# Per-tile comparisons with a scalar column, attention probabilities read from PSUM, and destination one-hots made by VectorE, in a graph network kernel

## The edit

- Three comparisons that were one broadcast `tensor_tensor` for four tiles become four `tensor_scalar` each, one per tile, with the tile's number as a scalar column: the bins one-hot of the slots stage (now against float32 columns, still bfloat16 in and out), the slot one-hot of the sums stage, and the one-hot of the collection stage.
- In the sums stage, which streams the scattered rows, the destination one-hot and the gather index move from ScalarE to VectorE. The one-hot was |iota - column| per tile and then relu(1 - that) for the quad; it becomes four comparisons. Its buffer `dist` goes.
- In the attention stage the transposed probabilities stay in PSUM, in two buffers instead of one; the ScalarE copy to SBUF goes, and the message product reads PSUM.

```diff
--- before.py
+++ after.py
@@ -629,9 +629,9 @@
 
 def bins_hot(dve, sh, cols, to, it, d, k):
 
-    return dve.tensor_tensor(to, sh.bins_b[:, None, :].to_broadcast([P, QUAD, HALVES]),
-                             cols.bin_b[:, quad_tiles(it, d, k), None].to_broadcast([P, QUAD, HALVES]),
-                             ALU.is_equal)
+    for u in range(QUAD):
+        ins = dve.tensor_scalar(to[:, u], sh.bins_b[:], cols.bin[:, quad_tile(it, d, k, u)], None, ALU.is_equal)
+    return ins
 
 
 def stage_places(nc, sh, cols, x, x_win):
@@ -1238,21 +1237,6 @@
 
         @block.scalar
         def _(act):
-            def index(it, d, k):
-                wait(act, gathered[k], it.before(d, 16 * QUAD))
-                act.activation(gat_idx[:, k, :], sh.src_cols[:, quad_tiles(it, d, k)], ACT.Copy).then_inc(idx_set[k], 1)
-
-            def spread(it, d, k):
-
-                wait(act, *freed(hot_set, k, 1, it, d))
-                for u in range(QUAD):
-                    ins = act.activation(dist[:, u, :], sh.iota[:], ACT.Abs, scale=-1.0,
-                                         bias=sh.rel_cols[:, quad_tile(it, d, k, u)])
-                ins.then_inc(dist_set[k], 1)
-                wait(act, dist_set[k], it.after(d))
-                wait(act, *freed(summed, k, 2, it, d))
-                act.activation(hot[:, k % 2], dist[:], ACT.Relu, scale=-1.0, bias=ones[:, 0:1]).then_inc(hot_set[k], 1)
-
             def keep(it, h):
                 at = slot_tiles(it, 0, h)
                 wait(act, slots_in[h], it.after(0, 16))
@@ -1290,9 +1274,6 @@
 
             def turns(it, bp, sums, last):
                 for k in range(SLOTS):
-                    if sums:
-                        go_ahead(it, last, k, index, 3)
-                        go_ahead(it, last, k, spread, 2)
                     if sums and k % 2:
                         keep(it, k // 2)
                     if bp and k == 0:
@@ -1307,10 +1288,8 @@
                         at_block(bp, turned_out)
                         at_block(bp, normed_out, -2)
             act.wait_ge(ready, 3)
-            start_ahead(act, index, 3)
-            start_ahead(act, spread, 2)
             act.wait_ge(made, n_made)
-            run_blocks(act, turns, dict(dmas=(0, 1), several=((16 * QUAD, 0), (16 * QUAD, 1))),
+            run_blocks(act, turns, dict(dmas=(1,)),
                            counts=(-3, -2, -1, 1), dmas=(-3,), several=((48, -3),))
 
         @block.vector
@@ -1319,6 +1298,18 @@
             dve.memset(xs[:, :, :, D:D + 1], 1.0).then_inc(ready, 1)
             dve.memset(ones[:], 1.0).then_inc(ready, 1)
 
+            def index(it, d, k):
+                wait(dve, gathered[k], it.before(d, 16 * QUAD))
+                dve.tensor_scalar(gat_idx[:, k, :], sh.src_cols[:, quad_tiles(it, d, k)], 0.0, None, ALU.max)\
+                    .then_inc(idx_set[k], 1)
+
+            def spread(it, d, k):
+                wait(dve, *freed(summed, k, 2, it, d))
+                for u in range(QUAD):
+                    ins = dve.tensor_scalar(hot[:, k % 2, u], sh.iota[:], sh.rel_cols[:, quad_tile(it, d, k, u)], None,
+                                            ALU.is_equal)
+                ins.then_inc(hot_set[k], 1)
+
             def add_low(it, k, low):
                 wait(dve, summed[k], it.after())
                 wait(dve, *freed(low_added, k, 1, it))
@@ -1334,10 +1325,10 @@
                 if k % 2 == 0:
                     wait(dve, slots_in[k // 2], it.after(d, 16))
                 wait(dve, slot_summed[k], it.before(d))
-                u = k % 2 * QUAD
-                dve.tensor_tensor(slot_hot[:, k], sh.iota[:, None, :].to_broadcast([P, QUAD, P]),
-                                  slots[:, k // 2, u:u + QUAD, D + 1:D + 2].to_broadcast([P, QUAD, P]),
-                                  ALU.is_equal).then_inc(slot_hot_set[k], 1)
+                for u in range(QUAD):
+                    ins = dve.tensor_scalar(slot_hot[:, k, u], sh.iota[:], slots[:, k // 2, k % 2 * QUAD + u, D + 1:D + 2],
+                                            None, ALU.is_equal)
+                ins.then_inc(slot_hot_set[k], 1)
 
             def slot_add_low(it, k, low):
                 wait(dve, slot_summed[k], it.after())
@@ -1371,6 +1362,7 @@
                 for k in range(SLOTS):
                     if sums:
                         go_ahead(it, last, k, slot_spread, 2)
+                        go_ahead(it, last, k, index, 3)
                         slot_add_low(it, k, places[2 * k])
                     if bp and k == 0:
                         wait(dve, sum_added[SLOTS - 1], it.before() if sums else TURNS)
@@ -1380,6 +1372,7 @@
                         add_low(it, k, windows[2 * k])
                         slot_add_high(it, k, places[2 * k + 1])
                         add_high(it, k, windows[2 * k + 1])
+                        go_ahead(it, last, k, spread, 2)
                     if bp and k == 1:
                         at_block(bp, lambda it, d: norm1.moments(dve, it, d), -1)
                         at_block(bp, lambda it, d: norm2.rescale(dve, it, d), -2)
@@ -1388,6 +1381,8 @@
             dve.memset(in_sum, 0.0).then_inc(zeroed, 1)
             dve.memset(out_sum, 0.0).then_inc(zeroed, 1)
             dve.wait_ge(zeroed, 2)
+            start_ahead(dve, index, 3)
+            start_ahead(dve, spread, 2)
             start_ahead(dve, slot_spread, 2)
             dve.wait_ge(weights, n_weights)
             dve.memset(eps[:], EPS).then_inc(made, 1)
@@ -1405,7 +1400,7 @@
             dve.wait_ge(bias_sum, 1)
             dve.tensor_scalar(b_qkv[:, 0, :], b_qkv[:, 0, :], HEAD_D ** -0.5, None, ALU.mult).then_inc(made, 1)
             dve.wait_ge(made, n_made)
-            run_blocks(dve, turns, dict(dmas=(0, 1, 2)), counts=(-3, -2, -1, 1), dmas=(-1,))
+            run_blocks(dve, turns, dict(dmas=(0, 1, 2), several=((16 * QUAD, 0), (16 * QUAD, 1))), counts=(-3, -2, -1, 1), dmas=(-1,))
 
 
 NODE_S = 7
@@ -1707,12 +1702,11 @@
         totals = sc.sb("totals", [P, WIDTH])
         inverse = sc.sb("inverse", [P, P])
         prob_t = sc.sb("prob_t", [P, P])
-        probs = sc.sb("probs", [P, 2, CHUNKS, HEADS])
 
         kv_ps = [sc.ps(f"kv_ps{i}", (P, QUAD, 2 * D)) for i in range(2)]
         turn_ps = sc.ps("turn_ps", (P, 3 * P))
         mask_ps = sc.ps("mask_ps", (P, 2, WIDTH))
-        back_ps = sc.ps("back_ps", (P, P))
+        back_ps = [sc.ps(f"back_ps{i}", (P, CHUNKS, HEADS)) for i in range(2)]
 
         ready, numbered, issued = (sc.sem(n) for n in ("ready", "numbered", "issued"))
         (idx_set, gathered, rel_in, win_in, curv_in, hot_set, expanded, vd_out, prod_set, dot_set, score_set, weighed,
@@ -1878,11 +1871,6 @@
                 wait(act, shift_set[g], it.after(d))
                 wait(act, *freed(prob_set, g, 1, it, d))
                 act.activation(weight[:, 0:WIDTH - 1], shifted[:, 0:WIDTH - 1], ACT.Exp).then_inc(exped[g], 1)
-
-            def probs_out(it, d, g):
-                wait(act, back_turned[g], it.after(d))
-                wait(act, weighed[4 * g + 3], it.before(d))
-                act.activation(probs[:, g].rearrange("p t h -> p (t h)"), back_ps[:], ACT.Copy).then_inc(probs_set[g], 1)
 
             act.wait_ge(ready, 3)
 
@@ -1900,8 +1888,6 @@
                         at_group(it, g, rows_out, -1)
                     if k % 4 == 2:
                         at_group(it, g, exps, -1)
-                    if k % 4 == 3:
-                        at_group(it, g, probs_out, -1)
             run_octs(act, turns, counts=(-1, 1, 2))
 
         @block.vector
@@ -1947,12 +1933,12 @@
 
             def weigh(it, d, k):
                 g, u = k // 4, k % 4
-                wait(dve, probs_set[g], it.after(d))
+                wait(dve, back_turned[g], it.after(d))
                 wait(dve, vd_out[k], it.after(d))
                 wait(dve, *freed(stored, k, 4, it, d, 16))
                 dve.tensor_tensor(message[:, k % 4].rearrange("p u (h c) -> p u h c", c=HEAD_D),
                                   vd[:, k].rearrange("p u (h c) -> p u h c", c=HEAD_D),
-                                  probs[:, g, u * QUAD:(u + 1) * QUAD, :, None].to_broadcast([P, QUAD, HEADS, HEAD_D]),
+                                  back_ps[g][:, u * QUAD:(u + 1) * QUAD, :, None].to_broadcast([P, QUAD, HEADS, HEAD_D]),
                                   ALU.mult).then_inc(weighed[k], 1)
 
             last = WIDTH - 1
@@ -2224,9 +2210,10 @@
 
             def spread(it, d, k):
                 wait(dve, summed[k], it.before(d))
-                dve.tensor_tensor(hot[:, k], sh.iota[:, None, :].to_broadcast([P, QUAD, P]),
-                                  sh.slot_low[:, quad_tiles(it, d, k), None].to_broadcast([P, QUAD, P]),
-                                  ALU.is_equal).then_inc(hot_set[k], 1)
+                for u in range(QUAD):
+                    ins = dve.tensor_scalar(hot[:, k, u], sh.iota[:], sh.slot_low[:, quad_tile(it, d, k, u)], None,
```

(16 more changed lines are left out.)

## What the kernel has to compute

```python
agg_s2d = mean over edges of x[src], by dst        # 128 columns
agg_d2s = mean over edges of x[dst], by src
x = layernorm(x + x @ W_self + b_self + 0.5 * (agg_s2d @ W_s2d + b_s2d) + 0.5 * (agg_d2s @ W_d2s + b_d2s))
q = layernorm(x, g1, be1) @ Wq + bq                # k, v alike; 8 heads of 16
scores = sum(q[src] * k[dst], per head) / 4 + edge_attr @ Wc + bc
p = exp(scores - segment_max(scores, dst)[dst])
probs = p / segment_sum(p, dst)[dst]
out = zeros.at[src].add(probs * v[dst]) @ Wo + bo
x = layernorm(x + out + ffn(layernorm(x + out)))   # shortened
```

## Baseline

| stage, window us | PE | VectorE | ScalarE | GpSimd | TensorE clock | DMA share |
|---|---|---|---|---|---|---|
| slots, 130 to 2390 | 1799.10 | 1773.43 | 289.19 | 1737.81 | 0.75 | 0.46 |
| sums, 2480 to 4630 | 1452.97 | 950.78 | 1049.03 | 1600.04 | 0.83 | 0.46 |
| attention, 4630 to 6780 | 1201.57 | 1499.97 | 351.44 | 1623.12 | 0.77 | 0.61 |
| collection, 6780 to 8890 | 1164.39 | 848.59 | 212.41 | 1576.33 | 0.59 | 0.22 |

### Profiler output for the unedited kernel

How to read it: one execution, slowest core, us unless ns; L and a number is a source line. 1 busy time by engine, 2 the same in 40 slices (tenths; PEclk the granted TensorE clock), 3 DMA queues, 4 the chain that set the end, 5 groups by cost and what they waited for, 6 DMA issues and landing times. The chain is left out here.

```text
span 8893.6 us, 133168 instructions
## 1 busy us (share of the span) xinstructions
PE 5698.4 (64%) x28447; PEld 4741.2 (53%) x28448; DVE 5220.4 (59%) x15352; ACT 1935.8 (22%) x6350; POOL 6595.4 (74%) x6669
## 2 busy tenths in 40 slices
PE   5877788888556666766765555555553555555555
PEld 4666666666455555555544344434443455555555
DVE  8777777777634444444447767777674344444443
ACT  0111111111145555555521111111110011111111
POOL 3777777777677777777757777777776777777776
PEclk6777777777678888888877877778775565656665
DMA  6444444444344444444446666666663222222221
GB/s 143 125 125 127 127 126 126 125 127 126 101 109 128 126 126 128 128 128 125 127 114 157 158 156 156 155 158 157 157 156 82 56 58 58 58 58 58 58 58 51
DMA packets 1162030, 1028.13 MB, mean 116 GB/s; under 512 B 292755, under 2 KB 1002087, under 8 KB 1161975
## 3 DMA queue, kind: packets, MB, share of 16 engines
q1 hardware_dynamic: 948983, 587.50, 25.9%
q0 software_dynamic: 212992, 440.04, 18.5%
HBM read 751.47 MB, written 275.46 MB: 115 GB/s over the span
## 5 line engine op out<-in xcount | busy, mean ns | idle before, releaser
L862 POOL DMA_INDIRECT slot_tab<-p_rows,p_slot_idx x1664 | 1737.8, 1044 | 523.5 <-issue 434.7
L1792 POOL DMA_INDIRECT b_qs<-q_tab,b_gat_idx x1664 | 1637.7, 984 | 512.1 <-issue 448.0
L1161 POOL DMA_INDIRECT a_xs<-x,a_gat_idx x1664 | 1614.6, 970 | 534.7 <-issue 487.6
L2110 POOL DMA_INDIRECT d_rows<-messages,d_idx x1664 | 1600.3, 962 | 532.0 <-issue 476.0
L2131 PE MATMUL d_sum_ps<-d_rows,d_hot 128*128 128x128 f32 x3328 | 765.2, 404 | 855.8 <-issue 579.9
L1810 PE MATMUL b_kv_ps<-b_win,b_hot_t 128*128 128x256 f32 x3328 | 1101.6, 500 | 145.0 <-DVE b_hot_t L1923 135.7
L2131 PEld LDWEIGHTS d_sum_ps<-d_rows,d_hot 128*128 128x128 f32 x3328 | 678.0, 302 | 934.7 <-issue 636.2
L1810 PEld LDWEIGHTS b_kv_ps<-b_win,b_hot_t 128*128 128x128 f32 x3328 | 843.9, 262 | 354.8 <-DVE b_hot_t L1923 159.3
L1181 PE MATMUL a_sum_ps<-a_xs,a_hot 128*128 128x132 f32 x3328 | 610.3, 340 | 494.6 <-issue 455.9
L1181 PEld LDWEIGHTS a_sum_ps<-a_xs,a_hot 128*128 128x128 f32 x3328 | 540.2, 243 | 589.0 <-issue 523.8
L1338 DVE TENSOR_TENSOR a_slot_hot<-bins,a_slots 128x512 f32<-128x512 f32 x416 | 289.1, 695 | 777.6 <-DMA a_slots<-slot_tab 427.4
(11 more groups left out here) (248 smaller groups left out, 9837.2 us busy)
## 6 DMA issues: line engine op xcount, KB each, us to landing
a_slots<-slot_tab SPq DMA_DIRECT2D x208, 528.0 KB
p_attr_t<-edge_attr SPq DMA_DIRECT2D x416, 256.0 KB, 2.8
messages<-b_message SPq DMA_DIRECT2D x416, 256.0 KB, 2.5
p_rel<-rel_rows SPq DMA_DIRECT2D x416, 128.0 KB, 3.5
b_rel<-rel_rows SPq DMA_DIRECT2D x416, 128.0 KB, 4.0
b_win<-kv_win SPq DMA_DIRECT2D x416, 128.0 KB, 3.9
slot_tab<-p_rows,p_slot_idx POOLq DMA_INDIRECT x1664
a_xs<-x,a_gat_idx POOLq DMA_INDIRECT x1664
```

Source lines behind the costliest of these rows:

```text
L862: pool.indirect_dma_start(sh.slot_tab, bass.IndirectOffsetOnAxis(ap=slot_idx[:, k, u:u + 1], axis=0), rows[:, k, u, :], None).then_inc(sca ...
L1161: pool.indirect_dma_start(xs[:, k, u, 0:D], None, x, bass.IndirectOffsetOnAxis(ap=gat_idx[:, k, u:u + 1], axis=0)).then_inc(gathered[k], 16)
L1792: pool.indirect_dma_start(qs[:, k % 4, u, :], None, sh.q_tab, bass.IndirectOffsetOnAxis(ap=gat_idx[:, k % 4, u:u + 1], axis=0)).then_inc(g ...
L2110: pool.indirect_dma_start(rows[:, k, u, :], None, sh.messages, bass.IndirectOffsetOnAxis(ap=idx[:, k, u:u + 1], axis=0)).then_inc(gathered ...
```

## On the chip

Run time went down by 1.7%.

The changed kernel takes 8730.44 us (median of 4 runs, 8724.39 to 8732.97), against 8885.04 us before: a ratio of 0.9825, 95% interval 0.9808 to 0.9842: a fall of 1.75%, clear of the noise. The span of the profiled execution is 8729.0 us, 164.6 us under the 8893.6 us before.

The account below looks back on a forecast made before the run. GpSimd's indirect DMAs were taken to set the time. Slots -70, attention -50, collection -15 and sums -15 us sum to -150, some 8735 us, leaned down to 8725 us, range 8640 to 8860.

Parts of the forecast that it names:

- the forecast side: Whole kernel: the changed kernel was predicted to be faster, chance 0.85, against same 0.08 and slower 0.07.
- the four stage terms: Predicted changes per edge stage: slots -70, attention -50, collection -15 and sums -15 us, sum -150.
- GpSimd bounds every stage: All four edge stages: GpSimd's indirect DMAs run back to back, 1664 per stage, with about 0.31 us of issue between.
- Slots, forecast -70 us: Slots stage: cutting the 969 ns bins comparison removes 89 us of waiting; short comparisons give some back, leaving -70 us.
- the square of its length: Slots stage: waiting shared out by squares of instruction length, giving the bins comparison about 57%, 89 us.
- Attention, forecast -50 us: Attention stage: the message product loses its second SBUF input, saving 50 of 57 us of waiting.
- Collection, forecast -15 us: Collection stage: removing the long two-input operations behind most of its 20 us of waiting saves 15 us.
- Sums, forecast -15 us: Sums stage: one long comparison goes, but eight short ones and the index arrive on VectorE; net -15 us.
- VectorE has room: Sums stage: VectorE can take 1.6 us more per quad, about 650 us on 951 of 2150.
- The strongest way to the other side, 8950 us: Many short comparisons hold GpSimd up successively; 40 ns more per DMA in one stage is 67 us; slower, chance 0.07.

## Looking back

### Why the prediction was right

The predicted time was 8725 us; 8730 was measured, in the range and on the forecast side. Two of the four stage terms were too small and one had the wrong sign, and these nearly cancel: that the total came within 6 us is luck.

**The main cause.** GpSimd's indirect DMAs, back to back in all four edge stages, set the time, and long VectorE instructions with two SBUF inputs made some of those DMAs longer. The largest was the bins comparison of 128x784 and 969 ns: with this comparison alone cut into four comparisons with a scalar column, the old kernel went from 8886.29 to 8782.42 us, and the mean DMA of the slots stage from 1044 to 984 ns. In the trace a DMA that starts inside such an instruction is lengthened (up to 1.47 us inside a 0.69 us comparison, the less the later it starts), and one whose start lies before it mostly is not. The Trainium skill, "SBUF — State Buffer", section "Who interferes with whom", says that a VectorE instruction with two SBUF inputs contends with a GpSimd instruction that reads SBUF. The traces agree: with the second input in PSUM the message product, still 680 ns long, no longer lengthened the gathers, and a 0.96 us product of the slots stage with one input in PSUM did not either.

**GpSimd bounds every stage: right.** Its idle time per stage, 512 to 535 us, was 0.31 to 0.32 us per DMA before and stayed so in three stages; only its busy time fell there, and the span followed.

**Slots, forecast -70 us: the DMAs' span fell by 99.** The forecast gave the bins comparison 57% of the lengthening, 89 us, by the square of its length, and let the short comparisons give some back. Both made the gain too small; this is the term that was mis-sized. Before, the DMAs exceeded their median of 962 ns by 137 us in all (the forecast, which counted from 950 ns, had 156), and 108 of these belong to DMAs that start inside the bins comparison, 20 to those inside the four picks of 420 ns, 9 to those inside a 128x512 comparison with a scalar column. After, 44 us are left: 23, 18, and 2 for the new short comparisons. So the short comparisons themselves give back almost nothing, but some DMAs that they spare now start inside the other two. The square of the whole length fails because not the whole of an instruction hurts: the longest DMA lies 0.76 us over the median for a 969 ns instruction, 0.52 for 695 ns and 0.20 for 423 ns, so some 0.17 to 0.22 us of each cost nothing. When four short comparisons kept two SBUF inputs (359 ns each), they cost 14 ns per DMA more than with a scalar column, against 56 for the 969 ns instruction (the excess of the mean over the median fell from 82 to 26 ns); squares of the whole length would give 31. With 0.17 us taken off each length, 4 x (0.36 - 0.17)² over (0.97 - 0.17)² times 56 ns gives 13, an estimate from those numbers.

**Attention, forecast -50 us: 51 us by the DMAs' span.** With the probabilities copied to SBUF again the stage took 43 us more and the mean gather 979 in place of 954 ns, while GpSimd's idle time did not move. The other 8 us are within what the stage differs by between profiles of the same code (13 us with the bins comparison alone changed).

**Collection, forecast -15 us: -23.** The mean fell from 962 to 948 ns. This part was not run alone; in the kernel with only the bins comparison changed the stage, with its old code, was 9.5 us shorter as well, so the forecast size is not refuted.

**Sums, forecast -15 us: +14 with its start.** This is the step that failed. The slot one-hot did bring its share, 970 to 949 ns per DMA, 35 us; with it changed and the rest of the stage as before, the stage's DMAs span 2097.8 us instead of 2135.7. But "VectorE has room" was argued by the busy share: VectorE's busy time rose from about 964 to 1381 us in a stage of 2122, which is less than the forecast 650 us more, and still the kernel with the one-hots and the index moved is 50 us slower than the one without. With both back on ScalarE it takes 8680.58 us. Eleven of the 50 are the start of the stage (39.6 us of waiting for the first index, behind two memsets of 10.8 us each, in place of 12.7 and 15.7), 36 are 69 indices that came 0.5 us late, 3 are longer DMAs. VectorE begins each turn of four quads with about 4.3 us in which it waits for nothing that the profile shows, and the first index of a turn lies behind them. Neither taking the first indices past the memsets (8724.05 us) nor making the index ahead of the slot one-hot (8731.74 us) changed this: the late indices stayed when the index was the very first instruction after the 4.4 us. ScalarE has such holes of some 4.4 us too, but it had made its index 8 us or more ahead of the DMA (median), and VectorE 4.1 us or less at the head of a turn.

**The late indices go with TensorE's clock.** They were seen only where the granted clock was low. In a profile with the index on VectorE and a clock of 0.83 over the sums stage no index was late, and the stage with its start took 18 us more than with the index on ScalarE (2129.8 against 2111.5 us: 11 of the start, 7 of longer DMAs), where that of the changed kernel took 51 more. At 0.75, throughout the stage of the changed kernel, 69 were. One profile, that with the probabilities back in SBUF, has both: none at 0.83 in the first 900 us, 42 at 0.75 in the rest, and the clock had fallen before the first came. VectorE waits for TensorE's matmuls before it adds their sums; at 0.83 the index at the head of a turn was ready 4.1 us before its DMA, at 0.75 the DMA waited for it. So, as far as these profiles show, of the 50 us the 11 of the start do not hang on the clock, and the 36 are the price of an index made with little time to spare when the clock is low. No run set the clock by itself, and ScalarE's index was never seen in a sums stage at 0.75, so that it would be in time there is not shown.

**The strongest way to the other side, 8950 us: did not come.** It had short comparisons holding GpSimd up one after another. Eight of them per quad instead of four changed the mean DMA of the sums stage by 2 ns (949 and 947). The same section of the Trainium skill says that tensor_scalar can enter a two-port mode and contend in it. The traces agree that it contends: the longest slots DMA left, 1236 ns against a median of 958, starts inside a 128x512 comparison with a scalar column. Of the short ones the most that shows is 1077 ns for the longest gather of the sums stage, against a median of 944, and an index of 0.35 us beside the usual 0.15 to 0.17 on VectorE. It is the shortness that makes them cheap, more than the scalar column.

**What stays open.** What fills VectorE's 4.3 us at the head of a turn is not shown. Nor is why the granted clock over the sums stage was 0.83 in some profiles and 0.75 in others of nearly the same kernel, or whether the work moved to VectorE has a part in it: it was 0.83 or 0.84 before and with the index on ScalarE, and 0.83, 0.78, 0.78, 0.76 and 0.75 in the five profiles with it on VectorE. Moving the index alone, or the one-hots alone, was not tried.

### What to carry to other kernels

Where GpSimd's indirect DMAs set the pace, look at their maximum beside their median before looking at anyone's busy share: a tail of 0.5 to 0.8 us that coincides with long VectorE instructions with two SBUF inputs is time to be won, by shorter pieces or by an operand in PSUM. A scalar column in place of the second input is no cure for a long instruction: one of 128x512 still lengthened DMAs by up to 0.28 us. Do not move what the pacing engine waits for, such as a gather index, onto an engine because that engine is idle a third of the time; ask what stands ahead of it at the head of a loop, how long before its use it is ready, and whether that still holds when TensorE's clock is low. Test the parts of a change alone: here the other parts brought the gain and the move to VectorE took 50 us of it back, inside a total that looked as forecast.

### What the runs showed of the hardware that was not expected

- The delay grows faster than the length: a 969 ns instruction with two SBUF inputs costs 56 ns per DMA on average more than four short ones with a scalar column, four of 359 ns that do the same work 14 ns.
- A comparison with a scalar column lengthens indirect DMAs as well when it is long: those that start inside the 128x512 one of 0.48 us take up to 1236 ns (median 958). A 0.96 us product with one input in PSUM left them at 0.96 us.
- Four comparisons of 128x196 with a scalar column take VectorE 348 us per stage (286 ns each, overlapping), less than the one of 128x784 with 403 us, and less than four with two tensor inputs (494 us, 359 ns each).
- Kernels whose gather index is made by VectorE varied more between runs, and in four of the five the fastest run is that with the highest granted clock: 8712.08 us at 0.742 and 8737.98 us at 0.722 for one of them, against 8676 to 8683 us at 0.743 to 0.750 with the index on ScalarE.
